# Audio tower layer on one core: split of the value bias row, order of the low parts, place of the weight's magnitude spread

## The chip, the cores and the metric

One Trainium2 chip, one core. The metric is the device time of one launch in microseconds (us). A core has five engines that run their own instruction streams in order and meet at semaphores: PE (TensorE, matrix products), DVE (VectorE), ACT (ScalarE), POOL (GpSimd) and SP (SyncE, which here only issues transfers).

## What is computed

32 sequences of 750 frames with 8 channels are cut into 92 overlapping patches of 128 numbers, and each patch becomes a token of 128 features. Then come an attention layer and a quantised product, each behind a layernorm and with a residual:

```python
h = patches @ tok_W + tok_b                      # tokens, 32 x 92 x 128
y = layernorm(h)
xn = y / max(norm(y) / sqrt(128), 1e-5) * ln_g
act = silu(xn @ uv_w.T + uv_b)                   # u 256, v 256, base 128
q, k = rope(base * gamma + beta)                 # two rows of gamma and beta
kern = square(relu((q @ k.T + w_bias[idx]) / sqrt(128)))
h = h + y + (u * (kern @ v)) @ o_w.T + o_b
z = layernorm(h)
x_scale = 448 / max(abs(z)); w_scale = 448 / max(abs(weight))   # over the whole tensors
h = h + (fp8(z * x_scale) @ fp8(weight * w_scale)) / (x_scale * w_scale)
```

## The kernel before

The tokens are handled in 8 groups of 4 sequences (368 tokens, three tiles of 128 rows, the last overlapping). The engines run a software pipeline written out by hand: a function `step(k)` on each engine holds the work that this engine does in step k, for k from -3 on, and touches the groups k-1, k, k+1, k+2 and k+3 at different stages. What stands in `step` is the order in which the engine executes; semaphores named in the code (`wait_ge`) hold an engine until another has got that far. Nothing is reordered by a scheduler.

For a group g the stages are these. PE makes the tokens (`tokens`, line 450). DVE takes their statistics, means and variances (`first_statistics`, `first_means`, `first_variances`, lines 1114 to 1129), POOL raises the variances to the power -0.5 (`first_powers`, lines 870 to 877, tile rr), DVE makes offsets from mean and power (`gains`, tile nm, line 983), ACT or, for group 1 alone, DVE (`normalised`, line 1143) writes the normalised tokens xn, and PE transposes them (`transpose_tokens`, line 465). Products are made to fp32 accuracy out of three passes in a shorter type: every factor has a high part and a low part, the low part being the factor less its high part. ACT writes the high part xnTh (line 691), DVE the low part xnTl (`low_bits`, line 1135). PE multiplies both with the weight into base (line 341 to 343, `base_product`), v (the same lines, 256 columns) and u. POOL multiplies base with the cosines and its swapped copy bswp with the sines (lines 832 and 841, tiles pcos and psin), DVE makes q and k of them in four instructions, two that need only pcos (`rotate`, line 1006) and two that need psin (`rotate_rest`, line 1014), with the constants tq and tk, the rotated beta. PE makes the scores (line 382), DVE adds the bias (ssum, line 1093), ACT squares (kern), PE multiplies kern with v in two halves c = 0 and 1 (line 535, the second waits for `low_ready` of group k+2, since it overwrites the bank from which the low part is taken), DVE gates with u (prod, line 990), PE applies the output weight (line 566), and DVE joins (h, line 1025). PE's next `tokens` wait for that join three groups back.

Group 0 uses the weight as it comes from memory: its high part rawh is written by ACT (line 626), its low part rawl by POOL (line 826), in one piece of 640 columns before, and centring of group 0 is done by its offsets. The other groups use a weight that PE has centred (`centre`, lines 366 to 369) with the matrix `centring`, which POOL makes (line 874). `UV_PART` cuts it into three parts: base columns, v columns, u columns.

The bias rows lie in the tile row2, again as high part (partition 0) and low part (partition 32). DVE splits a stretch of it with `split_row` (lines 926 to 928, a cast and a subtraction on one partition).

The weight of the last product is scaled by its largest magnitude: DVE reduces it per partition (`weight_maximum`), PE spreads the 128 values over all partitions (`spread`, line 362, a product with the identity into kv_ps[0]), DVE takes the maximum (`weight_largest`, line 955) and computes the scale (`weight_scale`, in step 5). The step of the first three is `WEIGHT_STEP`.

## Time and profile before

| what | us |
|---|---|
| median of the runs | 99.1 |
| lowest and highest of 3 | 99.01, 99.25 |
| the profiled execution | 99.56 |
| its span in the trace | 97.7 |
| PE busy in it | 87.3 (89%) |
| DVE busy | 80.7 (83%) |
| ACT busy | 64.8 (66%) |
| POOL busy | 55.1 (56%) |

The span runs from the first to the last instruction in the trace; the time of the execution has 1.86 us more around it. Times of rows are microseconds from the span's start. A row's duration can overlap the next row's start by some 0.1 us, since an engine begins an instruction while the last one drains. The span has three stretches: a start-up to about 17.6 us in which group 0 goes through the stages, the steps 0 to 5 with the length of 7.5 to 8.7 us each (step k is counted here from PE's base product of group k+1), and an end of 31 us from 67 us on, in which the last groups, the global maximum and the quantised product follow each other.

### The profile page before, as it was taken

Reading aid. Unit: us, or ns where it says so; the run is one execution under the profiler, and the core shown is the slowest. Engines: PE = TensorE matmul, PEld = TensorE weight load, DVE = VectorE, ACT = ScalarE, POOL = GpSimd, SP = SyncE. Lnnn points to the kernel's source line nnn. Section 1 sums busy time; section 2 is a strip of 40 time slices with the busy share of each in tenths; the row PEclk is TensorE's granted clock in tenths of the full one; section 3 lists DMA queues with packets and bytes.
Section 4 is the critical chain, followed back from the end, with each engine's and each line's share of the span. In section 5 each row is a group of like instructions: output and inputs, shape, how many; then the busy total and the mean of one; then the engine's idle time right before and its main releaser. Section 6 shows DMA issues by size and latency. Waiting matters only on the chain. (4 is left out here: it accounts for less than half of the span.)

```text
span 97.7 us, 2074 instructions
## 1 busy us (share of the span) xinstructions
PE 87.3 (89%) x653; PEld 79.0 (81%) x653; DVE 80.7 (83%) x278; ACT 64.8 (66%) x154; POOL 55.1 (56%) x63
## 2 busy tenths in 40 slices
PE   5962999889999999999999999899989899949970
PEld 1552799789989999999999999899889886628850
DVE  5599899599898699799889789688879989699940
ACT  2715777894994798499399758966735125797640
POOL 1498549219179949938975994895739354000000
PEclk9999999999999999999999999999999999999998
DMA  1990000032033015004201100300000000001695
GB/s 40 334 281 6 0 0 0 10 85 69 0 77 78 3 26 133 2 0 87 74 0 40 44 0 0 84 0 0 0 0 0 0 7 3 0 0 34 177 256 151
DMA packets 6476, 5.13 MB, mean 53 GB/s; under 512 B 833, under 2 KB 6337, under 8 KB 6466
## 3 DMA queue, kind: packets, MB, share of 16 engines
q1 hardware_dynamic: 6048, 4.81, 18.3%
q10 hardware_dynamic: 418, 0.20, 0.8%
q8 instruction: 5, 0.08, 0.3%
q14 instruction: 5, 0.04, 0.2%
HBM read 2.37 MB, written 1.51 MB: 40 GB/s over the span
## 5 line engine op out<-in xcount | busy, mean ns | idle before, releaser
L535 PE MATMUL bank<-kern,vv 92*128 92x92 f32 x128 | 15.8, 275 | 0.2
L535 PEld LDWEIGHTS bank<-kern,vv 92*128 92x128 f32 x128 | 15.1, 192 | 0.6 <-issue 0.4
L860 POOL TENSOR_SCALAR yn<-h,mv,rr 128x128 f32<-128x128 f32 x18 | 14.6, 821 | 1.0 <-POOL rr L850 1.0
L832 POOL TENSOR_TENSOR pcos<-base,con 128x368 f32<-128x368 f32 x8 | 7.8, 975 | 11.8 <-ACT base L635 11.7
L635 ACT ACTIVATE uT<-bank 128x368 f32<-128x368 f32 x14 | 6.3, 475 | 9.3 <-PE bank L343 7.3
L566 PE MATMUL bank<-wo,prod 128*128 128x128 f32 x84 | 10.5, 275 | 0.0
L850 POOL TENSOR_TENSOR rr<-powin,expo 128x3 f32<-128x3 f32 x8 | 7.2, 899 | 5.8 <-DVE powin L1048 5.7
L877 POOL TENSOR_TENSOR rr<-powin,expo 128x6 f32<-128x6 f32 x7 | 9.9, 1421 | 0.7 <-DVE powin L1129 0.7
L566 PEld LDWEIGHTS bank<-wo,prod 128*128 128x128 f32 x84 | 10.3, 191 | 0.0
L841 POOL TENSOR_TENSOR psin<-bswp,con 128x368 f32<-128x368 f32 x8 | 8.3, 1040 | 3.0 <-DMA bswp<-base 2.3
L990 DVE SCALAR_TENSOR_TENSOR prod<-bank,uT 128x368 f32<-128x368 f32 x15 | 8.0, 536 | 2.0 <-ACT vv L635 1.0
L635 ACT ACTIVATE vv<-bank 92x512 f32<-92x512 f32 x16 | 8.6, 590 | 0.0
L341 PE MATMUL bank<-wuvh,xnTh 128*92 128x256 f32 x28 | 8.4, 301 | 0.0
L450 PE MATMUL bank<-wtok,xT 128*128 128x128 f32 x48 | 7.5, 296 | 1.0 <-DMA xT<-patches 0.8
L341 PE MATMUL bank<-xnTh,wuvh 128*128 128x368 f32 x21 | 8.1, 386 | 0.3 <-ACT uT L635 0.3
L450 PEld LDWEIGHTS bank<-wtok,xT 128*128 128x128 f32 x48 | 6.5, 204 | 2.1 <-DMA wtok<-tok_w 1.1
L596 PE MATMUL bank<-wout,yq 128*128 128x128 f32 x48 | 6.6, 283 | 1.7 <-DVE yq L1274 1.6
L596 PEld LDWEIGHTS bank<-wout,yq 128*128 128x128 f32 x48 | 5.7, 191 | 2.9 <-ACT wout L800 1.9
L342 PE MATMUL bank<-wuvh,xnTl 128*92 128x256 f32 x28 | 7.9, 281 | 0.0
L343 PE MATMUL bank<-wuvl,xnTh 128*92 128x256 f32 x28 | 7.8, 280 | 0.0
L678 ACT ACTIVATE bank<-bank,nm,ra 128x128 f32<-128x128 f32 x21 | 7.8, 437 | 0.0
L1014 DVE SCALAR_TENSOR_TENSOR qT<-psin,col,qT 128x368 f32<-128x368 f32 x8 | 4.8, 597 | 3.1 <-POOL psin L841 3.1
(154 smaller groups left out, 240.6 us busy)
## 6 DMA issues: line engine op xcount, KB each, us to landing
xT<-patches SPq DMA_DIRECT2D x8, 184.0 KB, 3.2
bswp<-base SPq DMA_DIRECT2D x12, 92.0 KB, 2.2
out<-h SPq DMA_DIRECT2D x7, 128.0 KB, 1.9
wuv<-uv_t SPq DMA_DIRECT2D x1, 320.0 KB, 3.2
out<-h SPq DMA_DIRECT2D x1, 224.0 KB, 2.7
out<-h SPq DMA_DIRECT2D x2, 112.0 KB, 2.4
con<-consts SPq DMA_DIRECT2D x1, 156.0 KB, 3.7
wo<-o_t SPq DMA_DIRECT2D x1, 128.0 KB, 3.1
```

Of the source, the lines that this page charges most:

```text
L341: mm(to, w[0], x[0], start=first, stop=False)
L342: mm(to, w[1], x[0], start=False, stop=False)
L343: return mm(to, w[0], x[1], start=False, stop=last)
L450: mm(ps[:, j * D:(j + 1) * D], xT[g.n % 4][:, t0:t0 + 128], wtok[:, :], start=(j == 0), stop=False)
L535: last = mm(per_batch(kv_ps[c], b), vv[g.par][:, b, c * 128:(c + 1) * 128], per_batch(kern[g.par], b), start=True, stop=True)
L566: last = mm(ps[:, j * D:(j + 1) * D], prod[g.par][:, c, t0:t0 + 128], wo[:, c, :], start=False, stop=(j == NT - 1 and c == 1), skip_group_ ...
L596: return mm(bank_[:, lo:lo + D], yq[q][:, t0:t0 + 128], wout[:, :], start=False, stop=stop)
L635: run(to, src, ACT.Silu, **kw).then_inc(silu_done, 1)
L841: nc.gpsimd.tensor_tensor(by_seq(psin[g.par][:, :]), by_seq(bswp[g.par][:, :]), every_seq(con[:, K_SIN:K_SIN + S]), ALU.mult).then_inc(p_r ...
L860: last = nc.gpsimd.tensor_scalar(yn[g.par][:, j, :], h2[:, (g.n * NT + j) * D:(g.n * NT + j + 1) * D], mv2[g.par][:, j, 0:1], rr2[g.par][: ...
L877: nc.gpsimd.tensor_tensor(rr1[g.par][:, :], powin1[g.par][:, :], expo[:, :], ALU.pow).then_inc(pow1_ready, 1)
L990: v.scalar_tensor_tensor(prod[g.par][:, c, :], kv_ps[c][:, 0:T], 1.0 / D, uT[g.par][:, c, :], ALU.mult, ALU.mult).then_inc(prod_ready, 1)
```

## The change

- `split_row` for the bias rows no longer takes the stretch from `R_OB` to `R_UB` (384 columns: output bias, which nothing reads there, and value bias) ahead of the first statistics. It takes the value bias alone (256 columns), behind the variances of group 0. PE waits for it (`rows_ready`) behind the transposes of group 0 and no longer ahead of the first centred part.
- ACT writes rawh in two pieces (`RAW_PARTS`), base columns (128) first, then the other 512. POOL makes the low part of the first piece where it made the whole, and that of the second behind the powers of group 1. PE waits for the second ahead of the v product of group 0.
- The rotated beta for q (tq) stays between the variances and gains of group 0; that for k (tk) goes behind the low part of the last weight piece (`low_weights(2)`), ahead of the rotations of group 0.
- POOL makes `centring` between the two powers of group 0 instead of behind both.
- In DVE's step the low part `low_bits(k + 2)` stands ahead of `first_means(k + 3)` and `first_variances(k + 3)`.
- `WEIGHT_STEP` goes from 2 to 5 (the reduction per partition to 4). The spread stands on PE ahead of the transposes of group 7 in step 5, no longer between the u products and the output product of step 2, and it waits for `sum_ready` (the scores have been read). PE waits for `wmax_read` ahead of kern times v in step 5 and no longer ahead of the scores of group 3. DVE's maximum stands behind the first rotation.

POOL from its first subtraction to the cosines of group 0, before (rawl is the low part of the raw weight, rr the powers; 128x3 those of group 0, 128x6 those of group 1):

```order
L821 TENSOR_TENSOR row<-rowf,row 1x384 [waits uvrow_high,unit_ready]
L826 TENSOR_TENSOR rawl<-wuv,rawh 128x640 [waits rawh_ready,uvrow_ready]
L870 TENSOR_TENSOR rr<-powin,expo 128x3 [waits powin1_ready]
L871 TENSOR_TENSOR rr<-powin,expo 128x3
L874 TENSOR_SCALAR centring<-con,col 128x128 [waits col_in,con_in]
L877 TENSOR_TENSOR rr<-powin,expo 128x6 [waits powin1_ready]
L832 TENSOR_TENSOR pcos<-base,con 128x368 [waits silu_done]
L841 TENSOR_TENSOR psin<-bswp,con 128x368 [waits swp_silu]
```

The same stretch of POOL, up to the sines of group 0, now:

```order
L823 TENSOR_TENSOR row<-rowf,row 1x384 [waits uvrow_high,unit_ready]
L830 TENSOR_TENSOR rawl<-wuv,rawh 128x128 [waits rawh_ready,uvrow_ready]
L877 TENSOR_TENSOR rr<-powin,expo 128x3 [waits powin1_ready]
L880 TENSOR_SCALAR centring<-con,col 128x128 [waits col_in,con_in]
L882 TENSOR_TENSOR rr<-powin,expo 128x3
L884 TENSOR_TENSOR rr<-powin,expo 128x6 [waits powin1_ready]
L830 TENSOR_TENSOR rawl<-wuv,rawh 128x512 [waits rawh_ready]
L839 TENSOR_TENSOR pcos<-base,con 128x368 [waits silu_done]
L848 TENSOR_TENSOR psin<-bswp,con 128x368 [waits swp_silu]
```

The 640 columns of rawl have become 128 in the old place and 512 behind the powers of group 1, and centring has gone ahead of the second power.

DVE in the start-up, from the split of the bias rows on, before (bn, mv and powin lead to the powers of group 0, rxg is their gain):

```order
L928 TENSOR_TENSOR row<-rowf,row 1x384 [waits setup]
L933 MEMSET amax 128x1
L1114 BN_STATS bn<-bank 128x6 [waits h_ready]
L1114 BN_STATS bn<-bank 128x6 x2
L1121 BN_AGGR mv<-bn 128x2 [waits raw1]
L1121 BN_AGGR mv<-bn 128x2 x2
L1128 TENSOR_SCALAR powin<-mv 128x3 [waits mean1]
L1129 TENSOR_SCALAR powin<-mv 128x3
L945 TENSOR_SCALAR tq<-con,col 128x92 [waits col_in]
L946 SCALAR_TENSOR_TENSOR tq<-con,col,tq 128x92 [waits setup]
L945 TENSOR_SCALAR tk<-con,col 128x92 [waits setup]
L946 SCALAR_TENSOR_TENSOR tk<-con,col,tk 128x92 [waits setup]
```

DVE in the start-up now, from the first statistics to the gains of group 0:

```order
L1123 BN_STATS bn<-bank 128x6 [waits h_ready]
L1123 BN_STATS bn<-bank 128x6 x2
L1130 BN_AGGR mv<-bn 128x2 [waits raw1]
L1130 BN_AGGR mv<-bn 128x2 x2
L1137 TENSOR_SCALAR powin<-mv 128x3 [waits mean1]
L1138 TENSOR_SCALAR powin<-mv 128x3
L936 CAST row<-rowf 1x256
L937 TENSOR_TENSOR row<-rowf,row 1x256 [waits setup]
L954 TENSOR_SCALAR tq<-con,col 128x92 [waits col_in,con_in]
L955 SCALAR_TENSOR_TENSOR tq<-con,col,tq 128x92 [waits setup]
L1110 TENSOR_SCALAR rxg<-rr,col 128x3 [waits pow0_ready,col_in,setup]
L1112 SCALAR_TENSOR_TENSOR nmrx<-mv,rxg 128x3 [waits gain_ready]
```

The split of 384 columns ahead of the statistics is gone, one of 256 stands behind the variances, and of the two pairs for tq and tk the second is no longer here.

DVE in step 2, from the rotation of group 3 to the last gate (prod), before:

```order
L1006 SCALAR_TENSOR_TENSOR qT<-pcos,col,tq 128x368 [waits cos_ready]
L1121 BN_AGGR mv<-bn 128x2 [waits raw1]
L1121 BN_AGGR mv<-bn 128x2 x2
L1128 TENSOR_SCALAR powin<-mv 128x3 [waits mean1]
L1129 TENSOR_SCALAR powin<-mv 128x3
L1135 SCALAR_TENSOR_TENSOR xnTl<-bank,xnTh 128x368 [waits xnT_ready]
L951 TENSOR_REDUCE wmag<-wffn 128x1 [waits ffnw_in]
L990 SCALAR_TENSOR_TENSOR prod<-bank,uT 128x368 [waits kv_ready,silu_done]
L1006 SCALAR_TENSOR_TENSOR kT<-pcos,col,tk 128x368 [waits cos_ready]
L990 SCALAR_TENSOR_TENSOR prod<-bank,uT 128x368 [waits kv_ready,silu_done]
L955 TENSOR_REDUCE wmag<-bank 128x1 [waits wmax_all]
```

DVE in step 2, the same stretch, now:

```order
L1015 SCALAR_TENSOR_TENSOR qT<-pcos,col,tq 128x368 [waits cos_ready]
L1144 SCALAR_TENSOR_TENSOR xnTl<-bank,xnTh 128x368 [waits xnT_ready]
L1130 BN_AGGR mv<-bn 128x2 [waits raw1]
L1130 BN_AGGR mv<-bn 128x2 x2
L1137 TENSOR_SCALAR powin<-mv 128x3 [waits mean1]
L1138 TENSOR_SCALAR powin<-mv 128x3
L999 SCALAR_TENSOR_TENSOR prod<-bank,uT 128x368 [waits kv_ready,silu_done]
L1015 SCALAR_TENSOR_TENSOR kT<-pcos,col,tk 128x368 [waits cos_ready]
L999 SCALAR_TENSOR_TENSOR prod<-bank,uT 128x368 [waits kv_ready,silu_done]
```

The low part xnTl has moved up by four instructions, and the two reductions into wmag are gone from this step.

PE in step 5 now, between the two halves of the v product of group 6 (before, the row of wmag isn't there):

```order
L342 MATMUL bank<-wuvh,xnTh 92x256
L343 MATMUL bank<-wuvh,xnTl 92x256
L344 MATMUL bank<-wuvl,xnTh 92x256
L363 MATMUL bank<-con,wmag 128x128 [waits sum_ready,wmax_part]
L464 MATMUL bank<-con,xn 128x128 [waits yT_ready,xn_ready]
L464 MATMUL bank<-con,xn 128x128 x2
L342 MATMUL bank<-wuvh,xnTh 92x256 [waits silu_done]
```

The spread stands in front of the transposes, which wait for xn.

The diff:

```diff
--- before.py
+++ after.py
@@ -225,3 +225,3 @@
         FIRST, LOOP_TO = -3, 5
-        WEIGHT_STEP = 2
+        WEIGHT_STEP = LOOP_TO
 
@@ -232,2 +232,3 @@
 
+        RAW_PARTS = ((2 * E, 2 * E + D), (0, 2 * E))
         UV_PART = ((2 * E, 2 * E + D), (E, 2 * E), (0, E))
@@ -377,4 +378,2 @@
                         wait(pe, prod_ready, 2 * g.n - 1)
-                    if g.n == WEIGHT_STEP + 1:
-                        pe.wait_ge(wmax_read, 1)
                     wait(pe, rope_ready, 2 * (g.n + 1))
@@ -491,3 +490,3 @@
                         pe.wait_ge(rows_ready, 1)
-                        pe.wait_ge(wuvl_ready, 1)
+                        pe.wait_ge(rawl_ready, 2)
                     else:
@@ -496,2 +495,6 @@
                         if half == 1:
+                            if k.n == WEIGHT_STEP:
+                                pe.wait_ge(wmax_part, 1)
+                                pe.wait_ge(sum_ready, k.n + 1)
+                                spread(kv_ps[0], wmag).then_inc(wmax_all, 1)
                             transpose_tokens(k + 2)
@@ -513,3 +516,2 @@
                     pe.wait_ge(uv_in, 16)
-                    pe.wait_ge(rows_ready, 1)
                     pe.wait_ge(uvrow_ready, 1)
@@ -520,2 +522,3 @@
                     transpose_tokens(g)
+                    pe.wait_ge(rows_ready, 1)
                     centre(1)
@@ -529,2 +532,4 @@
                     wait(pe, kern_ready, g.n + 1)
+                    if g.n == WEIGHT_STEP:
+                        pe.wait_ge(wmax_read, 1)
                     for c in range(2):
@@ -546,6 +551,2 @@
                         project_features(g, 3 + c, c * 128)
-                if k.n == WEIGHT_STEP:
-                    pe.wait_ge(wmax_part, 1)
-                    pe.wait_ge(prod_ready, 2 * k.n + 1)
-                    spread(kv_ps[0], wmag).then_inc(wmax_all, 1)
                 g = k
@@ -625,3 +626,4 @@
             act.wait_ge(uv_in, 16)
-            run(rawh[:, :], wuv[:, :], ACT.Copy).then_inc(rawh_ready, 1)
+            for lo, hi in RAW_PARTS:
+                run(rawh[:, lo:hi], wuv[:, lo:hi], ACT.Copy).then_inc(rawh_ready, 1)
 
@@ -824,4 +826,9 @@
 
-            pool.wait_ge(rawh_ready, 1)
-            nc.gpsimd.tensor_tensor(rawl[:, :], wuv[:, :], rawh[:, :].bitcast(F32), ALU.subtract).then_inc(rawl_ready, 1)
+            def low_raw(i):
+                lo, hi = RAW_PARTS[i]
+                pool.wait_ge(rawh_ready, i + 1)
+                nc.gpsimd.tensor_tensor(rawl[:, lo:hi], wuv[:, lo:hi], rawh[:, lo:hi].bitcast(F32),
+                                        ALU.subtract).then_inc(rawl_ready, 1)
+
+            low_raw(0)
 
@@ -870,3 +877,2 @@
                         nc.gpsimd.tensor_tensor(rr1[g.par][:, NT:], powin1[g.par][:, NT:], expo[:, NT:], ALU.pow).then_inc(pow0_ready, 1)
-                        nc.gpsimd.tensor_tensor(rr1[g.par][:, 0:NT], powin1[g.par][:, 0:NT], expo[:, 0:NT], ALU.pow).then_inc(pow1_ready, 1)
                         pool.wait_ge(con_in, 16)
@@ -875,4 +881,7 @@
                                                 ALU.add, ALU.mult).then_inc(centring_ready, 1)
+                        nc.gpsimd.tensor_tensor(rr1[g.par][:, 0:NT], powin1[g.par][:, 0:NT], expo[:, 0:NT], ALU.pow).then_inc(pow1_ready, 1)
                     else:
                         nc.gpsimd.tensor_tensor(rr1[g.par][:, :], powin1[g.par][:, :], expo[:, :], ALU.pow).then_inc(pow1_ready, 1)
+                        if g.n == 1:
+                            low_raw(1)
 
@@ -931,3 +940,2 @@
             split_row(R_B, R_B + D).then_inc(tokb_ready, 1)
-            split_row(R_B + D, R_UB).then_inc(rows_ready, 1)
             v.memset(amax[:, G - 1:G], 1e-12)
@@ -940,9 +948,10 @@
 
-            def ropes_of_beta():
+            def rope_of_beta(c):
 
+                dve.wait_ge(con_in, 16)
                 dve.wait_ge(col_in, 16)
-                for t, b, bs in ((tq, C_BQ, C_BQS), (tk, C_BK, C_BKS)):
-                    link(v.tensor_scalar(t[:, :], con[:, K_COS:K_COS + S], col[:, b:b + 1], None, ALU.mult))
-                    link(v.scalar_tensor_tensor(t[:, :], con[:, K_SIN:K_SIN + S], col[:, bs:bs + 1], t[:, :],
-                                                ALU.mult, ALU.add))
+                t, b, bs = ((tq, C_BQ, C_BQS), (tk, C_BK, C_BKS))[c]
+                link(v.tensor_scalar(t[:, :], con[:, K_COS:K_COS + S], col[:, b:b + 1], None, ALU.mult))
+                link(v.scalar_tensor_tensor(t[:, :], con[:, K_SIN:K_SIN + S], col[:, bs:bs + 1], t[:, :],
+                                            ALU.mult, ALU.add))
 
@@ -1152,3 +1161,4 @@
                 first_variances(g)
-                ropes_of_beta()
+                split_row(R_VB, R_UB).then_inc(rows_ready, 1)
+                rope_of_beta(0)
                 gains(g)
@@ -1170,2 +1180,3 @@
                 low_weights(2)
+                rope_of_beta(1)
                 rotate(g, 0)
@@ -1198,9 +1209,11 @@
                 rotate(k + 1, 0)
+                if k.n == WEIGHT_STEP:
+                    weight_largest()
+                low_bits(k + 2)
                 first_means(k + 3)
                 first_variances(k + 3)
-                low_bits(k + 2)
-                if k.n == WEIGHT_STEP:
+                if k.n == WEIGHT_STEP - 1:
                     weight_maximum()
                 gate(k, 0)
-                if isinstance(k.n, int) and k.n == LOOP_TO:
+                if k.n == WEIGHT_STEP:
                     weight_scale()
@@ -1208,4 +1221,2 @@
                 gate(k, 1)
-                if k.n == WEIGHT_STEP:
-                    weight_largest()
                 rotate_rest(k + 1)
```

## Rows read from the trace of the kernel before

**Rows 1.** Window of step 3: busy of PE, PEld, DVE, ACT, POOL, clock, DMA share, GB/s.
```profile
42.50:50.80 8.30, 8.30 (x74) 8.28 (x72) 7.36 (x28) 6.51 (x16) 6.44 (x7) 1.00 0.19 47
```
**Rows 2.** Timeline of PE, start-up: start, duration, line, tiles, idle before.
```profile
4.87 0.42 PE L455 MATMUL bank<-row,ones 128*128 128x384 f32 x1
...
9.72 0.46 PE L367 MATMUL bank<-wuv,centring 128*128 128x128 f32 x2 [1.71 <-POOL centring L874]
...
10.29 0.52 PE L465 MATMUL bank<-con,xn 128*128 128x128 f32 x3
...
13.13 0.39 PE L500 MATMUL bank<-row,ones 128*92 128x512 f32 x1
...
18.18 0.81 PE L382 MATMUL bank<-qT,kT 128*92 128x92 f32 x8
...
19.96 0.55 PE L465 MATMUL bank<-con,xn 128*128 128x128 f32 x3 [0.25 <-ACT xn L725]
```
**Rows 3.** Timeline of DVE, start-up and group 0's rotations.
```profile
4.58 1.24 DVE L928 TENSOR_TENSOR row<-rowf,row 1x384 fp32r<-1x384 f32 x1
...
6.93 0.32 DVE L1128 TENSOR_SCALAR powin<-mv 128x3 f32<-128x3 f32 x1
...
7.23 0.25 DVE L945 TENSOR_SCALAR tq<-con,col 128x92 f32<-128x92 f32 x1
7.52 0.32 DVE L946 SCALAR_TENSOR_TENSOR tq<-con,col,tq 128x92 f32<-128x92 f32 x1
...
8.53 0.23 DVE L1101 TENSOR_SCALAR rxg<-rr,col 128x3 f32<-128x3 f32 x1
...
11.81 0.16 DVE L983 SCALAR_TENSOR_TENSOR nm<-mv,rr 128x6 f32<-128x6 f32 x1
...
13.64 0.89 DVE L1128 TENSOR_SCALAR powin<-mv 128x3 f32<-128x3 f32 x1
...
14.84 1.00 DVE L1006 SCALAR_TENSOR_TENSOR qT<-pcos,col,tq 128x368 f32<-128x368 f32 x1
...
17.24 0.59 DVE L1014 SCALAR_TENSOR_TENSOR kT<-psin,col,kT 128x368 f32<-128x368 f32 x1
```
**Rows 4.** Timeline of POOL, start-up.
```profile
5.48 1.74 POOL L826 TENSOR_TENSOR rawl<-wuv,rawh 128x640 fp32r<-128x640 f32 x1
7.39 0.89 POOL L870 TENSOR_TENSOR rr<-powin,expo 128x3 f32<-128x3 f32 x1 [0.17 <-DVE powin L1129]
...
10.26 1.32 POOL L877 TENSOR_TENSOR rr<-powin,expo 128x6 f32<-128x6 f32 x1 [0.68 <-DVE powin L1129]
13.53 0.97 POOL L832 TENSOR_TENSOR pcos<-base,con 128x368 f32<-128x368 f32 x1 [1.95 <-ACT base L635]
14.46 0.98 POOL L841 TENSOR_TENSOR psin<-bswp,con 128x368 f32<-128x368 f32 x1
```
**Rows 5.** Timeline of DVE, step 0.
```profile
21.23 0.54 DVE L1135 SCALAR_TENSOR_TENSOR xnTl<-bank,xnTh 128x368 fp32r<-128x368 f32 x1
...
22.66 0.92 DVE L1006 SCALAR_TENSOR_TENSOR kT<-pcos,col,tk 128x368 f32<-128x368 f32 x1
```
**Rows 6.** Timeline of POOL, step 0.
```profile
22.22 0.97 POOL L841 TENSOR_TENSOR psin<-bswp,con 128x368 f32<-128x368 f32 x1 [2.30 <-DMA bswp<-base]
```
**Rows 7.** Timeline of PE, steps 2, 3 and 5.
```profile
37.73 2.11 PE L535 MATMUL bank<-kern,vv 92*128 92x92 f32 x16
...
40.72 0.39 PE L362 MATMUL bank<-con,wmag 128*128 128x128 f32 x2
...
46.38 1.92 PE L535 MATMUL bank<-kern,vv 92*128 92x92 f32 x16
...
61.45 0.55 PE L465 MATMUL bank<-con,xn 128*128 128x128 f32 x3 [0.32 <-ACT xn L725]
```
**Rows 8.** Timeline of DVE, steps 1 and 2.
```profile
34.44 0.55 DVE L1025 TENSOR_TENSOR h<-bank,obias 128x384 f32<-128x384 f32 x1
...
38.14 0.53 DVE L1135 SCALAR_TENSOR_TENSOR xnTl<-bank,xnTh 128x368 fp32r<-128x368 f32 x1
```

## The prediction

> **What bounds the kernel now.** I read first the windows by step. In step 3 PE is busy for 8.30 of 8.30 us [rows 1]: in the middle of the program PE never waits, and a step costs what PE's instructions cost. So a change can pay in three ways only: an instruction less on PE, a wait less on PE, or an earlier start of the whole. The timeline of PE shows the waits of the start-up: 1.71 us ahead of the first centred part [rows 2], then a wait of 0.25 us for ACT's xn ahead of the transposes of group 2 at 19.96. Where two rows with the same work differ, there is a small wait inside: the 16 products of kern and v take 2.11 us at 37.73 and 1.92 us at 46.38 [rows 7]. Last I read DVE and POOL side by side in the start-up, where one of them always stands in front of PE.
>
> **A lock between DVE and POOL.** Three places show DVE standing still while a tensor operation of POOL runs. The variance at 6.93 takes 0.32 us and ends with rawl (5.48 + 1.74 = 7.22). The one at 13.64 takes 0.89 us for three numbers per partition and ends with pcos (13.53 + 0.97 = 14.50). The rotation at 14.84 takes 1.00 us and ends about 0.4 us after psin (14.46 + 0.98 = 15.44) [rows 3, 4]. Instructions that take one operand from a PSUM bank did not wait in this way. So a DVE instruction with operands in SBUF alone waits until POOL's tensor operation has ended, and what counts is which of them is first. The powers don't do it: the rotated beta at 7.52 takes 0.32 us beside the power of 7.39 + 0.89.
>
> The Trainium skill, "SBUF — State Buffer", section "Who interferes with whom", states that a DVE instruction with two SBUF inputs contends with a GpSimd instruction that reads SBUF and that the loser is blocked for the whole instruction. By that rule, the trace agrees for pcos, psin and rawl; for the power it doesn't. If the rule held for the power too, the split, which the change puts beside the first power, would wait for its end, and the first gain below would be about 0; that comes out as the second of the rivals and adds nothing to its chance.
>
> **Part 1: the value bias and the first piece of rawl (gain).** DVE is held by the split of 384 columns until 4.58 + 1.24 = 5.82, while the tokens of group 0 are there at 4.87 + 0.42 = 5.29 [rows 2, 3]. Without it the statistics begin at about 5.36: 0.46 us earlier. The variance no longer meets rawl, whose first piece takes 128 of 640 columns, 0.35 us, and is over by 5.85: 0.15 us more. Between variance and gain DVE had the four instructions of the betas, 7.23 to 8.53 = 1.30 us; now it has half of them, 0.65 us, and the split of 256 columns. That one is not in the trace: 1.24 us for 384 columns were partly a wait for POOL, so 0.62 us for cast and subtraction is my value (the nearest row without a wait is the split of 128 columns, about 0.5 us), with bounds of 0.5 and 1.2. So this stretch stays at 1.27 us. The power starts at 6.75 and ends at 7.64 [rows 4], ahead of DVE. Sum: group 0's gain and with it xn, the transposes (10.29) and the base product come 0.65 us earlier (0.05 to 0.75). The first centred part, which waited for centring at 9.72, needs it only behind one power, not two, and is then out of the way well before the transposes. PE's clock does not enter: the window of step 3 shows it at the full granted level, 1.00 (2.4 GHz), and the products of the start-up keep the same pace behind the wait of 1.71 us.
>
> **Part 2: the second piece of rawl (a new lock).** POOL runs the powers of group 1 at 10.26 - 0.65 = 9.61 to 10.93, and right behind them, without waiting for anybody, 512 columns of rawl: 512/640 of 1.74 = 1.39 us, to 12.3. PE's v product needs it at 13.13 - 0.65 = 12.5: no wait, with 0.1 us to spare. But DVE's offsets nm of group 1 wait for the same powers and have two operands in SBUF. They stood at 11.81 [rows 3] and would stand at 11.16; rawl has begun by then, and they come at 12.3: 0.5 us later than before. Behind them lie, on DVE, xn of group 1, both low weights, the variance of group 2, and the rotations of group 0. POOL's psin, which hangs on PE, is 0.65 us earlier (13.8 to 14.77); the variance arrives at 14.15 and gets through when psin is over, 0.25 us later than before. So of the 0.5 us half goes into a wait that was there before too.
>
> **Part 3: the beta for k (a cost on DVE).** Its two instructions, 0.65 us, now stand ahead of group 0's rotations: +0.25 + 0.65 = +0.9. The rotation at 14.84 no longer meets psin: 1.00 becomes the 0.59 of the like instruction at 17.24, -0.41. So k of group 0, complete at 17.24 + 0.59 = 17.83 before, is complete about 0.47 us later, at 18.3. PE's scores stood at 18.18, so they had 0.35 us to spare; allowing 0.1 us to start, they come at 18.4, 0.2 us later. The wait of 0.25 us ahead of the transposes at 19.96 swallows that [rows 2]. **The start-up gives nothing: 0**, with bounds of -0.45 (no lock) and +0.4 (the split takes 1.2 us).
>
> **Part 4: the low part ahead of the means.** In step 2 the low bits stood at 38.14 to 38.67 [rows 8], and the second half of kern times v waited for them: 2.11 - 1.92 = 0.19 us [rows 7]. Means and variances that go behind take some 0.5 us, so the wait goes away: -0.19. Step 1 has a like wait. There I take 0: the tokens that follow wait for the join, 34.44 + 0.55 = 34.99 [rows 8], which comes down from POOL's psin and not from PE, so the wait only moves to the tokens. In step 0 the low bits wait at 21.23 for ACT's xnTh anyway, and the variance that stood ahead of them now falls at about 22.15 to 22.3, where psin begins at 22.22 [rows 5, 6]. If psin is first, DVE stands for 0.95 us; 0.35 us of that it lost before in the rotation at 22.66 (0.92 instead of 0.59). The gates and k of group 1 come 0.95 - 0.35 = 0.6 us later. PE's slack there I estimate at the 0.35 us that it had in front of the scores of group 0, which leaves +0.25. It is an even chance; I count +0.1, bounds 0 and +0.6.
>
> **Part 5: the spread.** It took PE 0.39 us in step 2, of which some 0.16 us overlap with the output product right behind, as all rows of PE overlap here [rows 7]: -0.23. The two reductions of DVE around it leave step 2 too. In step 5 it falls into the wait of 0.32 us for ACT's xn ahead of the transposes at 61.45 [rows 7]. Its own wait, for the sum of the scores and the bias, holds PE with the transposes and the rest of step 5 queued behind; PE waits for nothing earlier than that sum anyway, so I take 0 for it, and 0.23 us if xn comes early enough that the cover is gone. Kern times v now waits for DVE's maximum, which stands right behind a rotation and has the whole half of the v product as cover: 0.
>
> ACT writes rawh in two pieces instead of one, an instruction more at a place where ACT then waits for POOL's rawl for 2 us or so: 0. SP's queue is not touched.
>
> **Sum.** 0 + 0.1 - 0.19 - 0.23 = -0.32 us: a span of 97.4, an execution of 99.24 against 99.56. The profiled execution lies 0.46 us above the median; I take the difference over to the median: 99.1 - 0.3 = 98.8.
>
> **The rivals.** *No lock at 11.2.* DVE's offsets run beside rawl, since they are only six numbers. Then k of group 0 is complete 0.5 us earlier than in part 3, the transposes of group 2 come 0.4 us earlier, and the sum is -0.7: 98.4. For it: nothing but their size, and the three numbers at 13.64 speak against. *The head's loss goes through.* The split takes its 1.24 us, so the first gain is 0.05 and no more, the lock holds all the same, k of group 0 is 0.9 us late, PE's slack of 0.35 + 0.25 us is used up and 0.3 to 0.4 us are left, the variance of step 0 meets psin (+0.25), and the 0.42 us of parts 4 and 5 don't make up for it: +0.2, 99.3. It decides from a k of group 0 that is complete after about 18.7. *The waits only move.* The waits of parts 4 and 5 hid others, as in step 1, and PE waits for DVE's joins instead: the spread's 0.23 us are all that is won, less 0.1 of step 0: 99.0.
>
> **How the numbers follow.** The measurement can tell 0.2% of the time, 0.2 us, from no change. Forecast with the lock, 98.55 to 98.95: 0.47. No lock, 98.0 to 98.5: 0.17. Only moved, 98.9 to 99.15: 0.17. Head's loss, 99.2 to 99.7: 0.19. Faster by over 0.2 us: the first two but for an edge, 0.60; same 0.22; slower 0.18. The range, 98.0 to 99.4, takes in the first three and half of the last.
>
> **What would show it.** Right: the transposes of group 0 start near 9.65; rawl's 512 columns end near 12.3 and nm stands right behind them with a long duration or a late start; k of group 0 ends near 18.3; kern times v in step 2 takes 1.92 us, and the spread lies inside a wait for xn. The forecast is wrong if nm runs near 11.2, if k of group 0 ends after 18.7, if PE's tokens in steps 1 to 3 show new waits for h, or if DVE stands through psin in step 0 and PE's scores of group 1 wait for it by more than 0.3 us.

## The result and the profile after

| | before | changed |
|---|---|---|
| median of 20 runs | 99.13 | 99.59 |
| lowest, highest | 98.92, 100.94 | 98.96, 100.14 |
| profiled execution, its span | 99.56, 97.7 | 99.57, 97.8 |

The ratio is 1.0044, with a 95% interval of 1.0028 to 1.0061: the changed kernel is 0.46 us slower, where 0.3 us faster was forecast. Of the two profiles alone no difference could be read: the profiled execution of before was a long one for its kernel, 0.43 us over the median; that of the changed kernel lies on its median. So rows of a single profile are compared below with those of other profiles too.

The timeline of PE in the changed kernel, start-up; the rows answer to [rows 2]:

```profile
3.73 1.65 PE L449 MATMUL bank<-wtok,xT 128*128 128x128 f32 x6 [0.25 <-DMA wtok<-tok_w]
5.04 0.67 PE L454 MATMUL bank<-row,ones 128*128 128x384 f32 x1
...
10.13 0.52 PE L464 MATMUL bank<-con,xn 128*128 128x128 f32 x3 [0.32 <-ACT xn L727]
...
12.98 0.39 PE L503 MATMUL bank<-row,ones 128*92 128x512 f32 x1
...
15.78 0.94 PE L449 MATMUL bank<-wtok,xT 128*128 128x128 f32 x6 [0.39 <-DVE wuvl L946]
...
18.92 0.89 PE L381 MATMUL bank<-qT,kT 128*92 128x92 f32 x8
...
20.49 0.55 PE L464 MATMUL bank<-con,xn 128*128 128x128 f32 x3
```

The transposes of group 0 start at 10.13, where 9.64 was forecast and 10.29 stood before. The token products of group 0 take 1.65 us and the product with the bias row 0.67 us; in the profile of before it was 0.42 us at 4.87. A wait is new: PE stands 0.39 us ahead of the tokens of group 3 for the last low weight. The scores come 0.74 us later than before, the transposes of group 2 0.53 us later.

The timeline of DVE in the changed kernel, answering to [rows 3]:

```profile
5.74 0.69 DVE L1123 BATCH_NORM_STATS2 bn<-bank 128x6 f32<-128x128 f32 x3 [1.68 <-PE bank L454]
...
6.82 0.17 DVE L1137 TENSOR_SCALAR powin<-mv 128x3 f32<-128x3 f32 x1
...
6.97 0.27 DVE L936 CAST row<-rowf 1x256 fp32r<-1x256 f32 x1
7.28 0.41 DVE L937 TENSOR_TENSOR row<-rowf,row 1x256 fp32r<-1x256 f32 x1
...
8.38 0.23 DVE L1110 TENSOR_SCALAR rxg<-rr,col 128x3 f32<-128x3 f32 x1
...
11.66 1.04 DVE L992 SCALAR_TENSOR_TENSOR nm<-mv,rr 128x6 f32<-128x6 f32 x1
...
14.37 0.96 DVE L1137 TENSOR_SCALAR powin<-mv 128x3 f32<-128x3 f32 x1
...
15.31 0.41 DVE L946 TENSOR_TENSOR wuvl<-bank,wuvh 128x256 fp32r<-128x256 f32 x1
15.64 0.25 DVE L954 TENSOR_SCALAR tk<-con,col 128x92 f32<-128x92 f32 x1
...
16.28 0.60 DVE L1015 SCALAR_TENSOR_TENSOR qT<-pcos,col,tq 128x368 f32<-128x368 f32 x1
...
18.27 0.60 DVE L1023 SCALAR_TENSOR_TENSOR kT<-psin,col,kT 128x368 f32<-128x368 f32 x1
```

The statistics begin at 5.74. The split of 256 columns takes two rows, 6.97 to 7.69. The offsets nm for six numbers per partition take 1.04 us, the variance of group 2 0.96 us.

The timeline of POOL in the changed kernel, answering to [rows 4]:

```profile
5.22 0.46 POOL L830 TENSOR_TENSOR rawl<-wuv,rawh 128x128 fp32r<-128x128 f32 x1
7.14 0.89 POOL L877 TENSOR_TENSOR rr<-powin,expo 128x3 f32<-128x3 f32 x1 [1.46 <-DVE powin L1138]
...
10.11 1.32 POOL L884 TENSOR_TENSOR rr<-powin,expo 128x6 f32<-128x6 f32 x1 [0.79 <-DVE powin L1138]
11.39 1.28 POOL L830 TENSOR_TENSOR rawl<-wuv,rawh 128x512 fp32r<-128x512 f32 x1
13.38 0.98 POOL L839 TENSOR_TENSOR pcos<-base,con 128x368 f32<-128x368 f32 x1 [0.71 <-ACT base L637]
14.31 0.98 POOL L848 TENSOR_TENSOR psin<-bswp,con 128x368 f32<-128x368 f32 x1
```

The second piece of rawl runs from 11.39 to 12.67. The offsets that were issued at 11.66 end at 12.70.

The timeline of PE in steps 2, 3 and 5, answering to [rows 7]:

```profile
38.15 1.92 PE L540 MATMUL bank<-kern,vv 92*128 92x92 f32 x16
```

```profile
61.20 0.46 PE L363 MATMUL bank<-con,wmag 128*128 128x128 f32 x2
61.50 0.49 PE L464 MATMUL bank<-con,xn 128*128 128x128 f32 x3
```

The wait inside kern times v is gone (1.92 us instead of 2.11), and the spread lies just ahead of the transposes of group 7. The window of step 3 of the changed kernel, with the columns of [rows 1], is as full as before:

```profile
42.50:50.80 8.30, 8.30 (x74) 8.28 (x72) 7.41 (x28) 6.61 (x17) 6.48 (x8) 1.00 0.18 45
```

From scores to scores the kernel's steps show where the time came and went, in profiles (us; steps 3, 4 and 6 are equal within 0.02 us in all four; the last two rows are experiments told below, with one filling product, whose result nothing reads, instead of five on PE ahead of the first tokens):

| kernel | scores of group 0 at | step 0 | step 1 | step 2 | step 5 |
|---|---|---|---|---|---|
| before | 18.18 | 7.52 | 8.70 | 8.72 | 7.91 |
| changed | 18.92 | 7.48 | 8.46 | 8.25 | 8.01 |
| before, one filler | 17.96 | 7.51 | 8.68 | 8.47 | 7.90 |
| changed, one filler | 18.80 | 7.49 | 8.46 | 8.24 | 8.01 |

Between the two kernels with one filler the steps 0 to 2 win 0.47 us (0.22 in step 1, 0.23 in step 2), step 5, where the spread now stands, loses 0.11, and the start-up loses 0.84.

### The profile page after: what moved, and what is told of

The parts are those of the page before. It is cut to its first block and busy times, and to the rows that moved or that the text cites. A ratio compares the mean times of both kernels' runs of the same rounds, so it can differ in the third digit from the quotient of the medians.

```text
span 97.8 us, 2080 instructions
## 1 busy us (share of the span) xinstructions
PE 89.6 (92%) x653; PEld 80.9 (83%) x653; DVE 80.5 (82%) x278; ACT 64.7 (66%) x155; POOL 54.4 (56%) x64
## 5 line engine op out<-in xcount | busy, mean ns | idle before, releaser
L867 POOL TENSOR_SCALAR yn<-h,mv,rr 128x128 f32<-128x128 f32 x18 | 14.1, 794 | 1.0 <-POOL rr L857 1.0
L449 PEld LDWEIGHTS bank<-wtok,xT 128*128 128x128 f32 x48 | 8.0, 243 | 2.2 <-DMA wtok<-tok_w 1.2
L449 PE MATMUL bank<-wtok,xT 128*128 128x128 f32 x48 | 9.2, 341 | 0.7 <-DVE wuvl L946 0.4
```

What stands on the lines that cost most here:

```text
L449: mm(ps[:, j * D:(j + 1) * D], xT[g.n % 4][:, t0:t0 + 128], wtok[:, :], start=(j == 0), stop=False)
L867: last = nc.gpsimd.tensor_scalar(yn[g.par][:, j, :], h2[:, (g.n * NT + j) * D:(g.n * NT + j + 1) * D], mv2[g.par][:, j, 0:1], rr2[g.par][: ...
```

## The experiments

Each experiment is compared with the kernel before, timed on the same chip beside it; its medians lie between 99.13 and 99.46 us from one such group to the next, so ratios are compared across groups.

**The two halves.** `e1_head` is the changed kernel with the old loop, `e1_loop` the old start-up with the new loop:

```diff
 # e1_head, against the changed kernel (the old spread is put back too)
-                low_bits(k + 2)
                 first_means(k + 3)
                 first_variances(k + 3)
+                low_bits(k + 2)
```

> The start-up half of the change alone (split of the value bias, two pieces of rawl, one beta later, centring ahead of the second power); the low parts and the spread stand as before. Theory A (the loss is made in the start-up: DVE's offsets of group 1 stand through the second piece of rawl, and k of group 0 is about 1.0 us late, of which PE passes on 0.5 to 0.7): slower than before by 0.5 to 0.8 us. Theory B (the loss lies in the loop or in the end, the start-up is even): within 0.2 us of before. In both the offsets nm of group 1 last about 1.0 us.

> The loop half alone: low part ahead of the means, spread in step 5, start-up as before. Theory A: faster than before by 0.2 to 0.45 us. Theory B: slower than before by about 0.4 us, or even if the two halves share the loss.

Half one: 100.01 against 99.40, ratio 1.0068 (1.0043 to 1.0092). Half two: 99.07, ratio 0.9985 (0.9952 to 1.0017), and on another chip (`e5_loop`, below) 0.9964 (0.9947 to 0.9981). The loss is made in the start-up: theory A. Here `e1_head` shows a start at the full pace of PE:

```profile
3.69 1.27 PE L451 MATMUL bank<-wtok,xT 128*128 128x128 f32 x6 [0.20 <-DMA wtok<-tok_w]
...
9.57 0.52 PE L466 MATMUL bank<-con,xn 128*128 128x128 f32 x3 [0.97 <-ACT xn L727]
```

```profile
15.20 0.94 PE L451 MATMUL bank<-wtok,xT 128*128 128x128 f32 x6 [0.38 <-DVE wuvl L946]
...
18.34 0.89 PE L383 MATMUL bank<-qT,kT 128*92 128x92 f32 x8
...
19.94 0.55 PE L466 MATMUL bank<-con,xn 128*128 128x128 f32 x3
```

These are the forecast's numbers: transposes of group 0 at 9.57 (9.64), scores at 18.34 (18.4), transposes of group 2 at 19.94 (19.96). But this execution took 99.64 us, the shortest of the 12 of its kernel, whose median is 100.01, and behind these rows it is late all the same: scores of group 1 at 25.83, where before had them at 25.70. The reason comes with the beta for k.

**The lock.** `e1_nolock` puts the second piece of rawl back to the first:

```diff
             low_raw(0)
+            low_raw(1)
...
-                        if g.n == 1:
-                            low_raw(1)
```

> The changed kernel with both pieces of rawl at the old place, 128 and then 512 columns, ahead of the first power. Theory A (the lock): nm of group 1 lasts 0.15 us again, k of group 0 is 0.5 us or more earlier than in the changed kernel, and the time falls by 0.4 to 0.6 us against the changed kernel, to 0.0 to 0.2 us under before. Theory B (not the lock): it stays at 99.5 to 99.6.

> The changed kernel again, on the chip of the three others, as their yardstick: 99.6, 0.46 us above before. If PE's clock in the first 9 us varies from execution to execution, the six token products at 3.7 us take 1.4 us in some profiles and 1.65 us in others, of any of these kernels.

Without the lock 99.12, ratio 0.9963 (0.9947 to 0.9978); the changed kernel beside it 99.53, 1.0018 (1.0002 to 1.0035). The 0.4 us between the medians are the place of the second piece of rawl, the only difference between the two. DVE in `e1_nolock`:

```profile
11.62 0.16 DVE L991 SCALAR_TENSOR_TENSOR nm<-mv,rr 128x6 f32<-128x6 f32 x1
```

And PE: the tokens of group 3 no longer wait, and the scores wait for k.

```profile
15.14 0.83 PE L449 MATMUL bank<-wtok,xT 128*128 128x128 f32 x6
...
18.35 0.89 PE L381 MATMUL bank<-qT,kT 128*92 128x92 f32 x8 [0.20 <-DVE kT L1022]
```

`e4_lock_only` is the opposite, the kernel before with nothing but the two pieces, the second behind the powers of group 1:

```diff
-            nc.gpsimd.tensor_tensor(rawl[:, :], wuv[:, :], rawh[:, :].bitcast(F32), ALU.subtract).then_inc(rawl_ready, 1)
+            low_raw(0)
...
                         nc.gpsimd.tensor_tensor(rr1[g.par][:, :], powin1[g.par][:, :], expo[:, :], ALU.pow).then_inc(pow1_ready, 1)
+                        if g.n == 1:
+                            low_raw(1)
```

> The kernel before with rawl in two pieces, the second behind the powers of group 1, and nothing else of the change. If the lock is the cost: nm of group 1 lasts 1.0 us, k of group 0 is complete 0.2 to 0.5 us later than before, and since PE's scores have 0.35 us to spare and the transposes of group 2 another 0.25, the time rises by 0 to 0.3 us only. Rival (the lock alone makes the whole loss): +0.5 us or more.

99.94 against 99.46, ratio 1.0047 (1.003 to 1.0064): the lock alone makes a loss as large as that of the whole change, more than I expected of it. The rows say how:

```profile
11.68 1.04 DVE L992 SCALAR_TENSOR_TENSOR nm<-mv,rr 128x6 f32<-128x6 f32 x1
```

```profile
15.79 0.94 PE L451 MATMUL bank<-wtok,xT 128*128 128x128 f32 x6 [0.40 <-DVE wuvl L947]
...
18.74 0.81 PE L383 MATMUL bank<-qT,kT 128*92 128x92 f32 x8
...
20.52 0.33 PE L466 MATMUL bank<-con,xn 128*128 128x128 f32 x1 [0.25 <-ACT xn L727]
```

K of group 0 is complete at 17.64 + 0.59 = 18.23, well ahead of the scores at 18.74. So the scores did not wait for k: PE was late already, by the 0.40 us that it stood for the last low weight ahead of the tokens of group 3. (This profiled execution, 100.25 us, was the longest of the 12, but the wait is the same 0.38 to 0.40 us in all seven other profiles of kernels with the late piece.)

**The beta for k.** `e4_beta_only` is the kernel before with the beta for k behind `low_weights(2)`; `e2_betas` is the changed kernel with both betas in the start-up.

```diff
                 low_weights(2)
+                rope_of_beta(1)
```

> The kernel before with the beta for k behind the low weights, and nothing else. Xn of group 0 can only come earlier by what DVE needs less ahead of the gain, down to the end of the first power, 0.3 us; k of group 0 comes 0.3 to 0.6 us later than before, which PE's slack hides in full or but for 0.1 us: within 0.2 us of before. Rival: +0.3 or more, if the slack is not there in most executions.

> The changed kernel with both betas in the start-up again, as before. If PE pays for the 0.65 us that the beta for k takes ahead of the rotations, the time falls by 0.2 to 0.4 us against the changed kernel: xn of group 0 comes 0.6 us later, but k of group 0 doesn't. If only the lock counts, it stays within 0.1 us of the changed kernel or rises, since the whole start-up moves back by 0.6 us with the lock still in it.

Alone: 99.73 against 99.46, ratio 1.0014 (0.9985 to 1.0043). The interval reaches from 0.15 us faster to 0.43 us slower, so the time doesn't settle it. In the rows the move does cost something. The scores are held by k; the transposes of group 2, at 19.85, are 0.12 us later than in before with one filler, but the first product of kern and v, and the scores of group 1 with it, are 0.34 and 0.42 us later:

```profile
18.41 0.89 PE L382 MATMUL bank<-qT,kT 128*92 128x92 f32 x8 [0.19 <-DVE kT L1015]
...
21.18 1.99 PE L535 MATMUL bank<-kern,vv 92*128 92x92 f32 x16
```

The same rows of before with one filler:

```profile
17.96 0.81 PE L382 MATMUL bank<-qT,kT 128*92 128x92 f32 x8
...
20.84 1.92 PE L535 MATMUL bank<-kern,vv 92*128 92x92 f32 x16
```

There is a second way from the scores that doesn't lead over the transposes: DVE's sum with the bias, ACT's square (kern) and kern times v. ACT's kern ends at 21.03 in `e4_beta_only`, and PE begins 0.15 us behind it; in before with one filler it ends at 20.61, 0.23 us ahead of PE. In all nine profiles with the beta for k behind the low weights kern times v begins 2.76 or 2.77 us behind the scores and takes 1.99 us; in the eleven others it begins 2.86 to 2.88 us behind them and takes 1.92 or 1.93. So this way has only 0.11 us to spare. `e1_nolock` and `e1_loop`, with and without the moved beta, show its price: the transposes of groups 0 and 2 stand alike in them (10.10 and 10.11, 19.79 and 19.78), the scores of group 0 at 18.35 and 18.01, those of group 1 at 25.84 and 25.52, 0.32 us later with it. That the time follows is not shown: the medians of the two are 99.12 and 99.07.

With both betas in the start-up the changed kernel gets slower: 100.03 against 99.31, ratio 1.0085 (1.0056 to 1.0114). The transposes of group 0 move to 10.45, and the lock stays. So in the changed kernel taking the move back costs more than it gives. Of the late scores the moved beta is a part all the same: from the transposes of group 2 to the scores of group 1 the changed kernel takes 5.91 us, `e4_lock_only` 5.74.

**The pace of PE in the start-up.** Of 15 profiles of kernels with five fillers, 9 show the first token products slow, like the changed kernel (called half pace here), and 6 come to full pace within them, like before. The granted clock reads 1.00 in both, so only durations tell: 0.67 or 0.42 us for the product with the bias row, and 1.65 or 0.94 us for the six token products that follow. The fillers, products ahead of the first tokens whose result nothing reads, were varied:

```diff
-        FILL = (5, 2, 1)
+        FILL = (1, 2, 1)
```

> The changed kernel with one filling product, so that PE comes to the token products from idleness and stays at half pace through them. Theory C: token products of 1.65 us in the profile, statistics at about 5.7, and a time at that of the changed kernel or up to 0.2 us above, 99.5 to 99.8. Rival: no relation.

> The kernel before with one filling product. Theory C: the token products take 1.65 us and end near 9.2, ahead of the first centred part at 9.7, the statistics begin at 5.8 as before, so the time is within 0.15 us of before, and the difference of changed and before, each with one filler, is 0.4 to 0.6 us.

> The start-up half of the change with one filling product, which holds PE at half pace through the token products (as in the two kernels with one filler). Theory C: statistics at 5.65 instead of 5.17, transposes of group 0 at 10.0 to 10.1 instead of 9.57, k of group 0 complete near 18.8 instead of 18.29, scores at 18.8 instead of 18.34, transposes of group 2 at 20.4 instead of 19.94, and a time of +0.6 us against before, as the half with five fillers has in its median. Rival: the same 9.6 and 18.3 at either pace.

One filler keeps PE at half pace. The kernel before does not care: 99.28 against 99.27, ratio 0.9998 (0.9984 to 1.0012). The changed kernel stays where it was: 99.53, 1.003 (1.0018 to 1.0041), 0.32% above before with one filler, a little less than the 0.4 to 0.6 us expected. The start-up half: 100.26 against 99.46, 1.008 (1.005 to 1.0109), with the rows

```profile
3.73 1.65 PE L451 MATMUL bank<-wtok,xT 128*128 128x128 f32 x6 [1.95 <-DMA wtok<-tok_w]
...
10.13 0.52 PE L466 MATMUL bank<-con,xn 128*128 128x128 f32 x3 [0.94 <-ACT xn L727]
```

and, behind them, scores at 18.91 and transposes of group 2 at 20.50, where, at full pace, the transposes of group 0, the scores and the transposes of group 2 stood at 9.57, 18.34 and 19.94. The whole start-up of this half follows the pace of the first token products, 0.56 us. Its profiled execution, 100.80 us, was the longest of the six, and the intervals of the half with five and with one filler overlap, so the rows show this and the times don't settle it. The start-up of the kernel before does not follow that pace, as its profile with one filler shows:

```profile
3.67 1.65 PE L450 MATMUL bank<-wtok,xT 128*128 128x128 f32 x6 [1.89 <-DMA wtok<-tok_w]
...
10.06 0.52 PE L465 MATMUL bank<-con,xn 128*128 128x128 f32 x3
```

> The changed kernel with six instead of five filling products on PE ahead of the token products, so that PE has no gap in front of them. In the profiles so far the first six token products take either 1.65 us (PE at half pace) or 1.3 to 1.4 us and the next ones 1.65 or 0.94. Theory C (half pace at the start costs the changed kernel about 0.5 us and the one before nothing, since there the statistics wait for the split row anyway): if the filler brings the full pace, the token products take 0.8 to 1.0 us, the statistics begin at 5.3, and the time falls by 0.2 to 0.5 us against the changed kernel. If the filler doesn't change the pace: 0.1 to 0.2 us slower, since the tokens begin later. Rival (the pace at the start is without weight): no change although the pace changes.

> The kernel before with six filling products. Theory C: within 0.1 us of before whatever the pace, since DVE's split row holds the statistics until 5.8. Rival: it gains or loses as much as the changed kernel does.

With six fillers (`FILL = (6, 2, 1)`): changed 99.32, ratio 0.9999 (0.9979 to 1.0019); before 99.40, 1.0006 (0.9994 to 1.0019). Against one filler the changed kernel gains 0.2 to 0.3 us and the other doesn't, as theory C wants, but in the changed kernel's one profile the first token products still take 1.52 and the second 1.65 us. That full pace makes the gain is not shown by it.

**The loop's two parts.**

> The kernel before with the low part ahead of the means in every step, nothing else. Prediction's part 4: -0.19 us in step 2, nothing in step 1, so -0.1 to -0.25 us. Rival: the wait of step 1 is a gain too, -0.4. Rival: DVE's order costs as much as it gives, 0.

> The kernel before with the spread of the weight's magnitude in step 5, nothing else. Prediction's part 5: -0.23 us, with the transposes of group 7 at most 0.05 us later against the row ahead of them. Rival: the join of step 2 takes it back, 0.

The low part ahead of the means alone (the reordering of the diff in `step`): 99.06 against 99.31, ratio 0.9972 (0.9954 to 0.9991). The spread in step 5 alone: 99.07, 0.9961 (0.9935 to 0.9987). Step 1 lasts 8.41 and 8.69 us in them, step 2 8.48 and 8.25. So the low part wins in step 1, which I had written off, and the spread in step 2. In step 5 the spread takes part of it back: 8.00 to 8.02 us in the profiles of kernels that have it there, 7.90 or 7.91 in the others. Kern times v stands only 0.03 us later against the scores, but takes 1.99 us instead of 1.92.

**Versions that might beat both.** `e2_early` has both pieces of rawl at the old place and the split of 256 columns ahead of the statistics; `e4_loop_256` is the old start-up with that shorter split, and the new loop:

```diff
-            split_row(R_B + D, R_UB).then_inc(rows_ready, 1)
+            split_row(R_VB, R_UB).then_inc(rows_ready, 1)
```

> The changed kernel with both pieces of rawl at the old place and the split of the value bias, 256 columns, ahead of the first statistics again. The split falls into DVE's wait for the tokens, so the stretch between variance and gain shortens by 0.75 us, less 0 to 0.35 us by which the statistics begin later. If the start-up sets the pace, 0.2 to 0.4 us faster than with the split behind the variances (99.12 on the last chip, against 99.4 before); if k of group 0 and POOL's cosines set it, less than 0.1 us.

> The loop half (low parts ahead of the means, spread in step 5) and, of the start-up, only the shorter split: 256 columns where 384 stood, still ahead of the statistics. -0.3 us against before as the loop half alone; at half pace the shorter split adds nothing, at full pace up to 0.1 us.

> The loop half alone again, on the chip of the next kernel. From the spans of both profiles (steps 1 and 2 together 0.7 us shorter than in the recorded profile of before, 0.46 us shorter than in the other profiles of the old start-up): -0.3 to -0.5 us against before.

> The loop half with the split of 256 columns ahead of the statistics. DVE is free at 5.45 instead of 5.82, so where PE's tokens are ready at 5.6 to 5.7 the statistics, and group 0's gain with them, begin 0.1 to 0.2 us earlier than in the loop half alone: 0.1 to 0.2 us faster than it. Rival (the spread between chips): no difference between the two.

`e2_early`: 99.12 against 99.31, 0.9991 (0.9974 to 1.0009). Its variance is held by the 512 columns of rawl until 7.26, so nothing is won. `e4_loop_256`: 98.77 against 99.46, 0.9926 (0.9904 to 0.9948), which promised more than the loop half. On one chip the two are equal: 98.88, ratio 0.9958 (0.9942 to 0.9975), and 98.90, 0.9964 (0.9947 to 0.9981), against 99.24. The loop half with the old start-up is a version that beats the kernel before, and so both, by 0.35 us; the shorter split adds nothing that shows here. Its subtraction of 256 columns still takes 1.12 us where the one of 384 took 1.24, beside the subtraction of POOL over 384 columns that ends at about 5.4.

## Why the prediction was wrong

**The bound and the lock: right.** PE is full in the middle. The offsets nm last 1.04 us behind the second piece of rawl, and they end with it, as part 2 had it. The split beside the first power took 0.41 us and not longer, as read from the beta beside the power. The rule that the prediction quotes from the Trainium skill, "SBUF — State Buffer", section "Who interferes with whom", is on DVE instructions with two SBUF inputs: nm is one, and the trace agrees that its six numbers were enough to be blocked; the split's subtraction is one too, and the power did not block it. The variances, which the prediction counts as agreeing, read one tensor in SBUF; that they are held (0.96 us for three numbers beside psin) is shown by the traces, but not by that rule.

**Part 1 is the first step that failed.** It took the statistics to begin at 5.36, from one row: the tokens of group 0 were there at 5.29 in the profile of before. That row belonged to an execution in which PE had come to its full pace early. The prediction put this aside ("PE's clock does not enter") by a window of step 3, which says nothing of the first products. In 9 of 15 profiles the pace comes later, the tokens are there at about 5.7, and the split row that the change takes away had hidden exactly that: DVE was held until 5.82 anyway. The forecast of -0.65 us is -0.16 in the changed profile and -0.03 between the two with one filler. The row of before at 10.29 was a late one besides: in the other profiles with that start-up the transposes stand at 9.97 to 10.17 in five and at 10.35 in the sixth. A smaller part is the split itself, 0.72 us and not 0.62. Where the pace was full, in `e1_head`, part 1 gave 0.72 us. The Trainium skill, "TensorE: Matmul & The Clock Gate", part 1, says of the clock's ramp that it is "run-variable", since it depends on a phase at the start that the program doesn't set. The profiles here vary in the same way, 9 to 6; that the slow products are this ramp is not shown, since the granted clock reads 1.00 beside them.

**Part 2 failed too: it counted one way too few.** Without the earlier start the last low weight comes at 15.31 + 0.41 = 15.72, against 14.92 before. I named it among the instructions queued on DVE, but followed only k to the scores, where it put slacks of 0.35 and 0.25 us. The tokens of group 3 wait for that weight with a slack of 0.35 us and with PE's whole stream behind them; they pass on 0.4 us. `e4_lock_only` shows the way by itself: k of group 0 in time, PE late, +0.47 us.

**Part 3 was right on k and wrong on what swallows it.** The rotation no longer met psin (0.60 us), k of group 0 in `e1_head` was complete at 18.29 (18.3 forecast), and the scores came at 18.34 (18.4). But "The wait of 0.25 us ahead of the transposes at 19.96 swallows that" follows PE's stream alone. From the scores over kern to kern times v there is 0.11 us to spare, and what is left goes through: the transposes of group 2 in `e1_head` stand at 19.94 as forecast, the scores of group 1 0.13 us later than before. So even where part 1 came true, the start-up gave a small loss and not 0.

**Part 4: right sum, wrong place.** In step 2 I took 0.19 us that not every execution loses: with before and one filler that product takes 1.92 us already. The long one goes together with POOL's output of group 0 lasting 2.78 instead of 2.36 us, which is in the profiles of before, `e1_head`, `e4_head_f1`, `e4_lock_only` and `e4_beta_only` and in none of the other three with the old order of the low part. It is a close race between POOL's third output instruction and DVE's k, which begin within 0.1 us of each other: in before k takes 0.59 us and POOL's instruction 1.21, in before with one filler k takes 0.79 and POOL's instruction 0.79. In step 1 I took 0, reading the join as a bound; it is no bound where POOL's output takes 2.36 us, and 0.22 us are won. The tie of step 0 fell well: the variance stands at 22.73 and psin at 23.15, so the +0.1 was nothing.

**Part 5: right in step 2**, -0.23 us, and too good in step 5, which it put at 0: the spread delays the transposes of group 7 by 0.05 us, and the step is 0.10 or 0.11 us longer. By the rows about half of the gain is left; the time of `e2_spread`, 0.1 to 0.65% shorter, leaves that open.

**The sum by what was measured**, in the profiles with one filler: start-up to the scores of group 0 +0.84 (forecast +0.2 there, and 0 behind it), step 0 -0.02, step 1 -0.22, step 2 -0.23, step 5 +0.11: +0.48 in these two executions, and +0.3 us in those two kernels' ratios. The rival "the head's loss goes through" was the case, with its mark (k of group 0 after 18.7; it was 18.87) and a price of +0.2 where 0.46 was measured; but it supposed a slow split, and the split was not slow, so it was near by luck.

## What to carry to other kernels

An instruction that is taken off a path wins only down to the next arrival, and one profile does not tell when that arrival comes in other executions; compare the row in several profiles before taking its whole time as a gain. When an engine is delayed, follow each instruction queued on it to its reader, not the last one alone; and a wait further down the same engine's stream does not swallow a delay that also travels over other engines. Where two engines hold each other up, a piece of work that is cut off to free a start must not go right behind the instruction for which the other engine waits: in all eight profiles with the late piece it was first.

## What the runs showed of the hardware

DVE and POOL hold each other up both ways. A subtraction of POOL over 512 columns held six numbers of DVE for 0.9 us (1.04 instead of 0.15). POOL's output instruction (a tensor_scalar, 128x128) took 1.21 us instead of 0.79 where it began together with DVE's k of 0.59 us. A power of POOL over three columns, 0.89 us long, held nothing: the split's subtraction beside it took 0.41 us.

PE's first products behind its start are slow or fast from one execution to the next (0.67 or 0.42 us for the same product), with a granted clock of 1.00 shown for both. Five or six fillers in front did not settle it; a single one left all three profiles slow.
